# Gate and up by seven block products instead of eight, with the hidden columns in two halves

**Profile.** How to read it: one execution, slowest core, us unless ns; L and a number is a source line. 1 busy time by engine, 2 the same in 40 slices (tenths; PEclk the granted TensorE clock), 3 DMA queues, 4 the chain that set the end, 5 groups by cost and what they waited for, 6 DMA issues and landing times.

```text
span 3762.0 us, 58015 instructions; the slowest of 8 cores (3742.0 to 3762.0 us)
## 1 busy us (share of the span) xinstructions
PE 3675.9 (98%) x24128; PEld 1984.9 (53%) x24128; DVE 681.7 (18%) x1152; ACT 1486.6 (40%) x1187; POOL 82.8 (2%) x205
## 2 busy tenths in 40 slices
PE   6999999999999999999999999999999999999999
PEld 4778877777654444444444444444444444444444
DVE  4655543332220000000000000000000000000000
ACT  3333567777853333333332222233333333322221
POOL 0000000000000000000000000000000000000000
PEclk9999999999999999999999999999999999999999
DMA  9761211111344444444455566644444444456653
GB/s 225 211 186 70 102 69 69 55 49 46 109 150 156 147 155 157 148 154 151 151 186 198 173 190 190 184 151 154 149 157 154 149 156 147 155 167 180 190 185 109
DMA packets 95487, 553.78 MB, mean 147 GB/s; under 512 B 11008, under 2 KB 15104, under 8 KB 37888
## 3 DMA queue, kind: packets, MB, share of 16 engines
q1 hardware_dynamic: 74368, 503.92, 39.1%
q0 software_dynamic: 11648, 29.37, 4.2%
q10 hardware_dynamic: 9216, 16.78, 1.7%
HBM read 512.28 MB, written 50.33 MB: 150 GB/s over the span
## 4 chain that ended last, share of the span: by engine, by line
PE 92%; DMA 4%; DVE 2%; issue 1%; ACT 1%; POOL 0%; DVEq 0%; ACTq 0%; POOLq 0%
PE u_ps L783 23%; PE g_ps L783 23%; PE d_ps L802 22%; PE o_ps L731 6%; PE s L713 6%; PE qb L688 5%; PE kvp L645 3%; PE kvp L636 3%; DMA x1s<-x_scr 2%; DMA Wkv<-wkv_in 1%; DVE xr L457 1%; DMA out<-x1s 1%; PE xtr L616 1%; ACT etb L584 0%; PE qb L701 0%
## 5 line engine op out<-in xcount | busy, mean ns | idle before, releaser
L559 ACT ACTIVATE sg<-stg 128x2048 bf16<-128x2048 f32 x384 | 731.5, 1907 | 1174.8 <-PE d_ps L802 557.2
L802 PE MATMUL d_ps<-sg,pT 128*128 128x512 bf16 x4096 | 894.5, 382 | 22.1 <-DVE x1s L529 22.1
L783 PE MATMUL u_ps<-xqT,sg 128*128 128x512 bf16 x4096 | 905.0, 379 | 0.0
L783 PE MATMUL g_ps<-xqT,sg 128*128 128x512 bf16 x4096 | 905.0, 379 | 0.0
L802 PEld LDWEIGHTS d_ps<-sg,pT 128*128 128x128 bf16 x4096 | 402.2, 98 | 514.2 <-issue 37.2
L783 PEld LDWEIGHTS u_ps<-xqT,sg 128*128 128x128 bf16 x4096 | 400.3, 98 | 483.8
L783 PEld LDWEIGHTS g_ps<-xqT,sg 128*128 128x128 bf16 x4096 | 400.3, 98 | 483.2
L584 ACT ACTIVATE etb<-s 128x1024 bf16<-128x1024 f32 x544 | 533.4, 1021 | 220.5 <-PE s L713 219.1
L524 DVE TENSOR_TENSOR pT<-u_ps,g_sb 128x1024 bf16<-128x1024 f32 x128 | 156.8, 1225 | 1589.0 <-PE u_ps L783 1589.0
L598 ACT ACTIVATE g_sb<-g_ps 128x1024 bf16<-128x1024 f32 x128 | 131.0, 1023 | 636.3 <-PE g_ps L783 636.3
L731 PE MATMUL o_ps<-Vt,etb 128*128 128x129 bf16 x4352 | 345.0, 220 | 14.6 <-DVE xr L457 12.2
(11 more groups left out here) (45 smaller groups left out, 767.8 us busy)
## 6 DMA issues: line engine op xcount, KB each, us to landing
stg<-w_g SPq DMA_DIRECT2D x128, 1024.0 KB, 5.7
stg<-w_u SPq DMA_DIRECT2D x128, 1024.0 KB, 5.7
stg<-w_d SPq DMA_DIRECT2D x128, 1024.0 KB, 5.7
xst<-x_tiles SPq DMA_DIRECT2D x32, 1024.0 KB, 8.4
xr<-x_tiles SPq DMA_DIRECT2D x16, 1024.0 KB, 4.8
x_scr<-xr SPq DMA_DIRECT2D x16, 1024.0 KB, 4.0
x1s<-x_scr POOLq DMA_DIRECT2D x64, 256.0 KB, 8.0
out<-x1s ACTq DMA_DIRECT2D x64, 256.0 KB, 8.7
```

The source lines that it names most:

```text
L559: s.activation(sg[n % NSG][:], stg[n % NSTG][:], AF.Sign).then_inc(sg_ok, 1)
L783: i = te.matmul(ps[:, 512 * hf:512 * hf + 512].rearrange("p (t n) -> p t n", t=4), w[:, 128 * c:128 * c + 128], xqT3[:, 4 * hf:4 * hf + 4, ...
L802: i = te.matmul(dps[t][:], pT[:, TOK * hc + 128 * t:TOK * hc + 128 * t + 128], w[:, 512 * cc:512 * cc + 512], start=(it == 0 and cc == 0), ...
```

**Timings so far.**

- time, median of 3 runs: 3969.11 us (3768.47 to 4296.73)
- profiled execution, its own time: 3763.6 us
- its span, slowest core: 3762.0 us
- granted TensorE clock, mean: 0.995
- PE busy: 3675.9 us (98%)
- DVE busy: 681.7 us (18%)
- ACT busy: 1486.6 us (40%)
- POOL busy: 82.8 us (2%)
- chain that ended last: PE: 92%
- of it u_ps, g_ps, d_ps: 23%, 23%, 22%
- DMA, mean: 147 GB/s

**Task.**

```python
x = x + attention(layernorm(x), Wq, bq, Wk, bk, Wv, bv)   # causal, 16 heads, 4 kv groups, s = 4096, E = 2048
x = x + ffn(layernorm(x), W_g, W_u, W_d)

def ternary_matmul(x, w):
    return jnp.matmul(x, jnp.sign(w).T)
xq = activation_quant(rms_norm(x))           # round(127 / max|x| * x) / (127 / max|x|), per token
g = silu(ternary_matmul(xq, W_g))            # W_g, W_u: 8192 x 2048
u = ternary_matmul(xq, W_u)
return ternary_matmul(g * u, W_d)            # W_d: 2048 x 8192
```

**Patch.** The quantised tokens stay integers (the factor max/127 of each token is kept in rq and rr and applied later). For each tile pair m, 256 columns of gate (m even) or up (m odd), signs and tokens are split into 2 x 2 blocks, and the four output blocks come from seven products of 8 matmuls (56 instead of 64 for the same weights). Sums of weight blocks are made for each m: two instructions of 2,048 elements on VectorE, one of 1,024 on Pool. Sums of token blocks are made once for each group of 1,024 tokens. VectorE combines the products in ten instructions, with two 512-wide copies on ScalarE. The hidden columns go in two halves, each with its own down product, with the partial sum in a scratch tensor x2; the down product has 8 tiles in a quarter instead of 16, eight slice buffers instead of seven, and banks taken in rotation. The quantisation of the last token tile moves between the first block products.

```diff
-NSG = 4
+NSG = 6
-NSL = 7
+NSL = 8
...
+            for hi in range(NH):
+                for m in range(32 * hi, 32 * hi + 32):
+                    w, o = sgp[tn(m) // 2 % 3], ssum[m % 2]
...
+                    gp.tensor_tensor(o[:, 2048:3072], w[:, 0:1024], w[:, 3072:4096], ALU.add
+                                     ).then_inc(xs_ok, 1)
...
+            def weight_sum(m, x):
...
+                if x == 0:
+                    i = v.tensor_tensor(o[:, 0:2048].rearrange("p (t n) -> p t n", t=2),
+                                        w4[:, :, 0, :], w4[:, :, 1, :], ALU.add)
+                else:
+                    i = v.tensor_tensor(o[:, 3072:5120], w[:, 2048:4096], w[:, 0:2048], ALU.subtract)
...
+            def post(m):
+
+                M4, M2, M1, M3, M6, M5, M7 = [bank("m", m, k)[:] for k in range(7)]
+                up, pair, n, pr = m % 2, m // 2, STEPS * m, 7 * m
...
+                v.tensor_tensor(C21, c4[:], M2, ALU.add).then_inc(post_ok, 1)
+                next_sum(m, 0)
...
+                v.tensor_tensor(C11, c4[:], M1, ALU.add).then_inc(post_ok, 1)
+                v.wait_ge(post_ok, n + 2)
+                v.tensor_tensor(C22, C11, C21, ALU.subtract).then_inc(post_ok, 1)
...
+                v.tensor_tensor(C22, C22, M3, ALU.add).then_inc(post_ok, 1)
+                next_sum(m, 2)
...
+                v.tensor_tensor(C22, C22, M6, ALU.add).then_inc(post_ok, 1)
...
+                if up:
+                    v.tensor_tensor(pT[2 * (pair % 16) + 1][:], Cc[:, 1024:2048], gs[:, 1024:2048],
+                                    ALU.mult).then_inc(post_ok, 1)
+                else:
...
+                    v.tensor_tensor(Cc[:, 1024:2048], Cc[:, 1024:2048], rr[:], ALU.mult
+                                    ).then_inc(post_ok, 1)
+                v.wait_ge(cp_ok, 2 * m + 2)
+                v.tensor_tensor(C12, c5[:], M3, ALU.add).then_inc(post_ok, 1)
+                v.wait_ge(prod_ok, pr + 7)
+                v.tensor_tensor(C11, C11, M7, ALU.subtract).then_inc(post_ok, 1)
+                v.wait_ge(post_ok, n + 8)
+                v.tensor_tensor(C11, C11, c5[:], ALU.subtract).then_inc(post_ok, 1)
+                v.wait_ge(post_ok, n + 9)
+                if up:
+                    v.tensor_tensor(pT[2 * (pair % 16)][:], Cc[:, 0:1024], gs[:, 0:1024],
+                                    ALU.mult).then_inc(post_ok, 1)
+                else:
+                    v.tensor_tensor(Cc[:, 0:1024], Cc[:, 0:1024], rr[:], ALU.mult).then_inc(post_ok, 1)
...
+                    post(m)
+                    if 1 <= m <= 4:
+                        quant(NO - 1, m - 1)
...
+            def copy(m, which):
...
+                s.activation((c4, c5)[which][:], bank("m", m, (0, 5)[which])[:], AF.Copy
+                             ).then_inc(cp_ok, 1)
...
+            def product(m, k):
+                w, ss = sgp[tn(m) // 2 % 3], ssum[m % 2]
+                a = (w[:, 3072:4096], ss[:, 1024:2048], ss[:, 2048:3072], w[:, 0:1024],
+                     ss[:, 3072:4096], ss[:, 0:1024], ss[:, 4096:5120])[k]
+                b = (B21, B11, B1, B12, B6, B22, B7)[k][:].rearrange("p (t n) -> p t n", t=4)
...
+                bank_wait("m", m, k)
+                out = bank("m", m, k)[:].rearrange("p (t n) -> p t n", t=4)
+                for c in range(8):
+                    i = te.matmul(out, a[:, 128 * c:128 * c + 128], b[:, :, 128 * c:128 * c + 128],
+                                  start=(c == 0), stop=(c == 7))
+                i.then_inc(prod_ok, 1)
...
+            for hi in range(NH):
+                if hi % 2 == 0:
+                    te.wait_ge(b_ok, 5 * (hi // 2 + 1))
+                for m in range(32 * hi, 32 * hi + 32):
+                    for k in range(7):
+                        product(m, k)
```

More of the change, by code:

```diff
@@ L31 @@
 NQ = 4
-DTILE = HT // 4
-PERGRP = 2 * HT + NQ * DTILE
-NW = NGRP * PERGRP
+NH = 2 * NGRP
+DT = 8
+PERH = 64 + NQ * DT
+NW = NH * PERH
+NMAT = 32 * NH
 NSTG = 3
-NSG = 4
+NSG = 6
 NETB = 6
-NSL = 7
+NSL = 8
 def build_program():
@@ L121, in build_program @@
     Vt4 = Vt[:].rearrange("p (t g d) -> p t g d", t=NT, g=G)
-    xqT3 = xqT[:].rearrange("p (t n) -> p t n", t=GT)
+    C11, C12, C21, C22 = [Cc[:, 512 * i:512 * i + 512] for i in range(4)]
     psum0 = (nc.psum_base, nc.psum_top)
@@ L133, in build_program @@
     nc.psum_base, nc.psum_top = psum0
[L134 to L139, removed]
+    bk = [PS(f"bk{i}", [128, 512], F32) for i in range(8)]
     def o_head(h):
@@ L184, in atoms, with bank, tn @@
         return [a for a in range(4) if a * n // 4 == i]
+    uses = []
+    for hi in range(NH):
+        for m in range(32 * hi, 32 * hi + 32):
+            uses += [("m", m, k) for k in range(7)]
+            if m == 6:
+                uses += [("x", NO - 1, half) for half in range(2)]
+        uses += [("d", s, 0) for s in range(32 * hi, 32 * hi + 32)]
+    uidx = {use: i for i, use in enumerate(uses)}
+    def bank(kind, a, b):
+        return bk[uidx[kind, a, b] % 8]
+    STEPS = 10
+    FREE = (0, 1, 2, 7, 5, 0, 8)
+    def tn(m):
+        return PERH * (m // 32) + 2 * (m % 32)
     c_in = SEM("consts_loaded")
@@ L229, in build_program @@
     sg_ok = SEM("weights_signed")
-    tile_ok = SEM("weight_tile_used")
+    prod_ok = SEM("product_done")
+    post_ok = SEM("product_sum_done")
+    cp_ok = SEM("product_copied")
+    ws_ok = SEM("weight_sum_done")
+    xs_ok = SEM("cross_sum_done")
+    b_ok = SEM("token_sum_done")
+    rr_in = SEM("rr_loaded")
+    r_out = [SEM(f"r{i}_stored") for i in range(NGRP)]
+    tile_ok = SEM("down_tile_used")
     si_ok = SEM("silu_done")
-    p_ok = SEM("p_done")
     d_ok = SEM("down_bank_done")
@@ L281, in store_xqf @@
                 y.dma_start(out=d_xq[j], in_=xqf[j % 2][:]).then_inc(xq_out[j % 2], 16)
+                y.dma_start(out=d_r[j], in_=rq[:, j:j + 1]).then_inc(r_out[j // GT], 16)
             def load_xqT(grp):
@@ L285, in load_xqT, with load_rr @@
                 y.wait_ge(xq_out[1], 16 * GT // 2 * (grp + 1))
-                y.dma_start(out=xqT3, in_=d_xq[GT * grp:GT * grp + GT].transpose([1, 0, 2])
-                            ).then_inc(xqT_in, 16)
+                for blk, kh, th in ((B11, 0, 0), (B22, 1, 1), (B12, 0, 1), (B21, 1, 0)):
+                    src = d_xq[GT * grp + 4 * th:GT * grp + 4 * th + 4][:, :, 1024 * kh:1024 * kh + 1024]
+                    y.dma_start(out=blk[:].rearrange("p (t n) -> p t n", t=4),
+                                in_=src.transpose([1, 0, 2])).then_inc(xqT_in, 16)
+            def load_rr(grp):
+                y.wait_ge(r_out[grp], 16 * GT)
+                src = d_r[GT * grp:GT * grp + GT].rearrange("t p o -> (t p o)")
+                y.dma_start(out=rr[:], in_=src.unsqueeze(0).broadcast_to([128, TOK])).then_inc(rr_in, 16)
             y.wait_ge(xtr_ok, NT)
@@ L313, in _ @@
                     load_xqT(0)
+            load_rr(0)
             store_xqf(NO - 2)
[L315 to L320, removed]
+            for n in range(4, NW):
+                if n == 30:
+                    store_xqf(NO - 1)
+                if n == PERH + 64 + 12:
+                    y.wait_ge(prod_ok, 7 * 64)
                     load_xqT(1)
+                    y.wait_ge(post_ok, STEPS * 64)
+                    load_rr(1)
                 load_w(n)
@@ L338, in _, with rstd2 @@
             gp.wait_ge(c_in, 16 * 6)
-            for j in range(NO):
+            def rstd2(j):
                 k = 7 * j
@@ L354, in _ @@
                 gp.tensor_tensor(qs[:, 8:9], qs[:, 3:4], qs[:, 7:8], ALU.mult).then_inc(pool_ok, 1)
+            for j in range(NO - 1):
+                rstd2(j)
             def load_slice(s):
+                hi, q, t = s // 32, s // 8 % 4, s % 8
+                if q == 0:
+                    gp.wait_ge(post_ok, STEPS * 32 * (hi + 1))
                 if s >= NSL:
                     gp.wait_ge(o_out[s % NSL], 16 * (s // NSL))
[L359 to L362, removed]
+                src = (d_x1, d_x2)[hi % 2]
+                gp.dma_start(out=x1s[s % NSL][:], in_=src[GT * (hi // 2) + t][:, 512 * q:512 * q + 512]
                              ).then_inc(sl_in[s % NSL], 16)
[L365 to L370, removed]
+            gp.wait_ge(pv_ok, NU)
+            for hi in range(NH):
+                for m in range(32 * hi, 32 * hi + 32):
+                    w, o = sgp[tn(m) // 2 % 3], ssum[m % 2]
+                    gp.wait_ge(sg_ok, tn(m) + 2)
+                    if m >= 2:
+                        gp.wait_ge(prod_ok, 7 * (m - 2) + 3)
+                    gp.tensor_tensor(o[:, 2048:3072], w[:, 0:1024], w[:, 3072:4096], ALU.add
+                                     ).then_inc(xs_ok, 1)
+                    if m == 3:
+                        rstd2(NO - 1)
+                if hi == 0:
+                    gp.wait_ge(x1_out[0], 16 * NO // 2)
+                    gp.wait_ge(x1_out[1], 16 * NO // 2)
+                for s in range(32 * hi, 32 * hi + 32):
+                    load_slice(s)
```

(123 more changed lines are left out.)

137 lines of the change are left out of this document (88 added, 49 removed).

**Outcome.** The kernel now needs 4.9% less time.

The kernel takes 3581.25 us (median of 4 runs, 3560.96 to 3592.28). Compared over undisturbed executions, the ratio to before is 0.9508 (95% interval 0.9477 to 0.9538): 4.9% faster.

What follows compares the result with a forecast made beforehand. The prediction took TensorE to bound the kernel in gate and up: 3764 - 221 + 20 - 15 = 3548, plus some 20 us for VectorE, expected 3570 us, 8 times in 10 between 3530 and 3690 us.

Steps and rivals of the forecast that it cites:

- Seven products instead of eight give back 221 us: Gate and up: a pair of weight tiles falls from 13.81 to 12.08 us, 221 us over 128 pairs.
- VectorE keeps up: some 11.2 of 12.08 us a pair: Gate and up: VectorE's twelve instructions take 10.7 us, plus under half a microsecond of waits, within TensorE's 12.08 us.
- The strongest way to the other side: Gate and up: Pool's cross sum slows VectorE's two-operand instructions, pair 14.5 us, kernel about 3,860 us; slower by over 2%: 0.07.
- +20 us: Around the block products: last tile's quantisation (9 us) and three more stage changes, a few microseconds each, about +20 us.
- -15 us: Down product: its 22.1 us of waiting for slices should mostly go with the eighth buffer, -15 us.
- The 20 us kept in reserve for VectorE: Whole kernel: some 20 us added to the sum of 3548 because VectorE has little to spare.

**Why the prediction was right, and where its sum was not.**

The forecast was 3570 us, between 3530 and 3690, and faster; the kernel took 3581.25 us, at 0.951 of before. The main cause of the gain is the one that was named, fewer matmuls on a TensorE that sets the end: 56 in place of 64 for a pair of weight tiles, 12.09 us instead of 13.81. But the total came out near the forecast because two things that the forecast did not have went opposite ways: the feed-forward part gained 26 us more than its sum, and attention, on the slowest core, lost 60 us, a loss that goes away with 16 tiny stores that the change brought along.

*Seven products instead of eight give back 221 us.* Shown. A pair of weight tiles takes 12.09 us in the trace where it took 13.81, with nothing waited for; times 128 that is 220 us.

*VectorE keeps up: some 11.2 of 12.08 us a pair.* Right in the total (10.92 us measured), for a reason that was partly luck. With the weights' cross sum of 1,024 moved from Pool to VectorE, VectorE is busy for 10.56 us a pair, that sum (0.68) included, so the twelve instructions take 9.9 us and not 10.7. Of the difference, 0.3 us is that the sums of 2,048 bf16 run at 1.22 us, not twice the 0.682 of 1,024; most of the rest is that many instructions start some 0.1 us before the last one is on record as ended. Pool's sum then adds about 1.0 us by slowing VectorE's instructions with two operands in SBUF (10.92 us a pair with it). The strongest way to the other side was this slowing, at 14.5 us a pair, over 3 us more than the 11.2; the mechanism exists, at a third of that price. TensorE's waits for VectorE's sums and results came to 12.5 us in all.

*Around it, +20 us and -15 us.* The first was for the last tile's quantisation and three changes of stage, the second for the slice buffers. Here the sum was too cautious. In the kernel after without the tiny stores, the feed-forward part went from 2694.6 us (core 6 of the kernel before, its slowest) to 2452.9 us (the slowest core), -241.7, where the forecast's terms make -216. The 20 us for starts and changes of stage are 12.5 us. The wait for slices gave back all of its 22.1 us, and some 11 us more: after these waits and at the end, the kernel before had a lower granted clock, in these windows of its trace (start:end, length; busy us and instructions of PE, PEld, DVE, ACT, POOL; granted clock; DMA share; GB/s).

```profile
2000.00:2285.00 285.00, 277.82 (x1273) 124.85 (x1272) 11.07 (x16) 76.16 (x40) 8.60 (x16) 0.99 0.55 176
2285.00:2310.00 25.00, 21.53 (x93) 9.33 (x92) 5.53 (x8) 5.62 (x3) 3.76 (x7) 0.93 0.83 223
...
3330.00:3700.00 370.00, 358.51 (x1640) 161.03 (x1639) 16.60 (x24) 97.88 (x52) 12.81 (x24) 0.99 0.58 180
3700.00:3762.00 62.00, 54.35 (x252) 24.44 (x250) 5.53 (x8) 8.75 (x5) 0.54 (x1) 0.96 0.22 73
```

The missing share of the clock times the length is 2.9 + 1.8 + 3.7 + 2.5 = 10.9 us, an estimate from two-digit clocks. The kernel after loses some 2.5 us in the same way at its own end (granted clock 0.98 over its last 123 us). Together: -221 - 22.1 - 10.9 + 12.5 + 2.5 = -239, of the 241.7 measured. The 20 us kept in reserve for VectorE were not needed.

*What the prediction did not have: attention.* It took for granted that a stage whose matmuls stay as they are keeps its time, and passed over a one-line store of a scale factor. That line is 16 stores of 128 four-byte pieces. Without them the kernel took 3523.9 us, 0.937 of before on the same chip, with all cores within 6 us; with them 0.951, 3561 to 3592 us, with cores up to 75 us apart. The difference, 0.951 - 0.937 of some 3770 us, is about 51 us; the fastest execution with them, in which no core's mean clock was under 0.995, lost 37 us. Such stores added to the kernel before cost from 8 to some 55 us (81 us where two cores also ran at a granted clock of 0.81 for a time), two in each place 233 us; one 256-byte row in the place of each column cost nothing.

On the slowest core of the profiled execution attention ended 67 us later than on the core that escaped: TensorE stood for 25 us in the middle of its instruction stream, its clock dropped for some microseconds after most of these stretches (about 14 us, from the granted clock in slices of 20 us), and a plateau of granted clock at 0.81 from 759 to 920 us took about 29 us (0.19 of 153 us, an estimate; the rest of that time went at half clock). The first two are the stores'. The plateau appeared on pairs of cores in two executions with stores, and in neither of two others with them, one of these with twice as many. Each of the four began on both cores of a pair within 0.3 us, 5 to 6 us after both had come back from half clock behind such a stretch; but other pairs came back together and had none, and what brings it on stays open. Of the 242 us that the feed-forward part gains, 60 were lost in attention by that core, against where it was before: -242 + 60 = -182, and the ratio of 0.951 is about -185 us.

That what TensorE lacks in these stretches is its instructions is inferred: no producer, no buffer and no other wait is recorded for them, they fall inside a run of like matmuls, and the long ones end some 13 to 19 us after a tiny store was issued, by the core itself or by its neighbour: in one execution of the kernel before with 16 such stores, all seven stretches of over 3 us ended 15.4 to 18.7 us after a store of the neighbour, and none so after one of the core's own. Their places speak for it too: at one and the same instruction, with 13,500 of TensorE's recorded ones before it, two cores of the kernel after stopped (until 631.54 and 632.80 us), three of the kernel before with 16 such stores (631.57 to 653.55) and three of that with 32 (685.39 to 699.54). What on the way of the instructions waits for these stores was not tried. That a neighbour's stores count, and these come at another moment of a core's own program in each execution, may be why one core escapes in one execution and not in the next; that is not shown.

**What to carry to other kernels.**

Look at the pieces of a DMA, and not only at its bytes: 16 columns of 128 four-byte values, which no instruction of the stage waits for, can stop a TensorE-bound stage, on the core that stores them and on its neighbour. 128 rows of 4 KB did not, nor did one row of 256 bytes, so gather such factors and store them in long rows. When a change leaves a stage's arithmetic alone, still compare the time at which the next stage starts, core by core: that one number separated the loss in attention from the gain behind it. And before work is moved from VectorE to Pool, see which VectorE instructions with two SBUF operands fall beside it; here moving 0.68 us a pair away cost VectorE 1.0 us.

**What the runs showed of the hardware.**

- 128 pieces of 4 bytes, 512 bytes in all, landed 7.7 to 15.7 us after issue (median 9.9, on core 2 of the kernel after), and with them in the queue the 512 KB stores of quantised tokens landed after 9.0 us (median, core 3) where before took 3.1. The Trainium skill, "DMA: Bandwidth & Descriptors", Specifications, puts the least transfer at line rate at 512 B and says that smaller ones are read, modified and written; the trace agrees that they are slow. That they also stop TensorE, as in the kernel before with 32 of them added (3991.74 us), and that of a neighbouring core too (a stretch of 4.54 us on core 2, 15.7 us after core 3's store), goes beyond what the page says.
- Such an idle stretch of TensorE was followed by its lower level of 1.2 GHz: after 5.57 us of it the granted clock was 0.50, two score matmuls took 1.06 us instead of 0.59, and the pace was back some 5 us later. On a core without the plateau (core 5 of the kernel after) 21.6 us of such stretches and about 12 us of lower clock make up the 34 us by which it left attention later than in before. The plateaus at 0.81 lasted 160 to 161 us each, with the stretches of half clock that fell into two of them, and on both cores of a pair alike.
- Pool's sum of 1,024 bf16 took 2.46 us on average (2.11 at the least), VectorE's 0.68. Beside Pool's, VectorE's instructions with both operands in SBUF grew (2236 instead of 1225 ns, 834 instead of 692), and those with an operand in PSUM did not (679 and 681 ns). The Trainium skill, "SBUF — State Buffer", "SBUF: two separate sides", says that a VectorE instruction with two SBUF inputs and a Pool instruction that reads SBUF lock each other out for a whole instruction. The trace agrees: Pool's sum ran from 1510.54 to 1512.66 us, and VectorE's multiplication, started at 1511.34, ended at 1513.74, about its own 1.2 us after Pool's end.
